# Setup tile by tile, normalisation and chain one round sooner, chain steps between evictions

### What is the reference?

```python
xn = layernorm(x)
q, k, v = xn @ Wq.T * 32 ** -0.5, xn @ Wk.T, xn @ Wv.T
g = log_sigmoid(xn @ Wg.T)
for t in range(1024):                      # for each batch row and head
    S = S * exp(g[t])[:, None] + k[t][:, None] * v[t][None, :]
    y[t] = q[t] @ S
attn = (layernorm(y) * gamma + beta) @ Wo.T
ffn = gelu(xn @ mxfp4(up_kernel) + up_bias) @ mxfp4(down_kernel) + down_bias
return x + attn + ffn
```

### Which lines change?

In the setup, ScalarE instead of VectorE makes the high halves of the first group's tiles, between the second and the third weight; the copies of the identity come after the statistics, under a semaphore of their own. ScalarE evicts two banks of round 0 before it starts on the first slice's quantisation, and each of round 0's three evictions waits for the low half of its weight. The normalisations of groups 1, 2, 3 go from rounds 1, 5, 9 to rounds 1, 4, 8, with the loads of x ahead of them. Each step of group 0's first-half chain moves one round ahead (states from round 15 to 14), while the second half's decays stay in round 15, now ahead of that round's v. In the list, the first gap shrinks from 3 to 1; R2 is cut into R2 (doubling) and R3 (whole chunk) with one Al piece between them; D of group 1 goes ahead of the states' matmuls, R1 of group 1 goes from behind LN to ahead of Y, and the second half's D goes ahead of the last Al.

```diff
-FIRST_GAP, STATES_GAP, NORM_GAP = 3, 4, 4
+FIRST_GAP, STATES_GAP, NORM_GAP = 1, 4, 4
...
-        queue += pieces("Ad", g, 1) + levels[:2] + [("R2", g, 1, 0)] + levels[2:]
-        queue += [("S", g, 0, 0)] if g else []
+        queue += pieces("Ad", g, 1) + levels[:1] + [("R2", g, 1, 0)] + levels[1:2] + [("R3", g, 1, 0)] + levels[2:]
+        queue.append(("S", g, 0, 0) if g else ("D", 1, 0, 0))
         queue += pieces("U", g, 1) + [("S", g, 1, 0)]
-        queue += [("D", g + 1, 0, 0), ("I", g + 1, 0, 0)] if more else []
-        queue += [("R1", g + 1, 0, 0)] if more and g else []
+        queue += [("D", g + 1, 0, 0)] if more and g else []
+        queue += [("I", g + 1, 0, 0), ("R1", g + 1, 0, 0)] if more else []
         queue += pieces("Y", g, 0) if g else [("gap", STATES_GAP, 0, 0)]
...
-            queue += [] if g else [("R1", 1, 0, 0)]
-            queue += pieces("Ad", g + 1, 0) + levels[:2] + [("R2", g + 1, 0, 0)] + levels[2:]
-            queue += [("D", g + 1, 1, 0), ("I", g + 1, 1, 0), ("R1", g + 1, 1, 0)] + pieces("U", g + 1, 0)
+            queue += pieces("Ad", g + 1, 0) + levels[:1] + [("R2", g + 1, 0, 0)]
+            queue += levels[1:2] + [("R3", g + 1, 0, 0)] + levels[2:3] + [("D", g + 1, 1, 0)] + levels[3:] + [("I", g + 1, 1, 0), ("R1", g + 1, 1, 0)] + pieces("U", g + 1, 0)
...
+NORM_ROUNDS = [1, 4, 8]
... SyncE
+                if r == 0:
+                    sp.wait_ge(ln_lo, 4)
+                    load_x(ORDER[1])
+                if dt == 2 and o + 2 < G:
+                    sp.wait_ge(ln_lo, 4 * (o + 2))
+                    load_x(ORDER[o + 2])
                 if dt == 0:
-                    if o + 1 < G:
-                        sp.wait_ge(ln_lo, 4 * (o + 1))
-                        load_x(ORDER[o + 1])
... ScalarE
                 act.wait_ge(proj, 4 * r + m + 1)
+                if r == 0:
+                    act.wait_ge(w_lo, 4 + m + 1)
...
-            for m in range(4):
+            for m in range(2):
+                high_halves(m, 0)
+            for j in range(NT):
+                act.wait_ge(ln_norm, j + 1)
+                nc.scalar.activation(hl[:, j, 0, :], nat[:, j, :], ACT.Copy).then_inc(ln_hi, 1)
+            for m in range(2, 4):
                 high_halves(m, 0)
...
-            quantise(0)
...
                 projected(r, 1)
+                if r == 0:
+                    quantise(0)
...
                 projected(r, 2)
+                if r == 14:
+                    for t in range(2):
+                        states_out(0, t)
...
-            for t in range(2):
-                states_out(0, t)
... VectorE
                 for j in range(NT):
-                    dve.wait_ge(ln_norm, 4 * n + j + 1)
-                    nc.vector.tensor_copy(hl[:, j, 0, :], nat[:, j, :]).then_inc(ln_hi, 1)
+                    if n:
+                        dve.wait_ge(ln_norm, 4 * n + j + 1)
+                        nc.vector.tensor_copy(hl[:, j, 0, :], nat[:, j, :]).then_inc(ln_hi, 1)
...
+            statistics(0, x_in, lambda j: 32)
             dve.wait_ge(id_in, 16)
-            chain.mark(nc.vector.tensor_copy(idb[:], idf[:]))
-            chain.mark(nc.vector.tensor_copy(idh[:], idf[:]))
-            statistics(0, x_in, lambda j: 32)
+            nc.vector.tensor_copy(idb[:], idf[:]).then_inc(id_ready, 1)
+            nc.vector.tensor_copy(idh[:], idf[:]).then_inc(id_ready, 1)
...
-                if r == 13:
+                if r == 12:
                     for t in range(2):
                         weights_out_in_block(0, t)
-                if r == 14:
+                if r == 13:
                     for i in range(2):
                         weights_out_levels(0, i)
                 codes_of(r)
                 scales_of(r + 1)
-                if r % DT == 1 and r // DT + 1 < G:
-                    n = r // DT + 1
+                if r in NORM_ROUNDS:
+                    n = NORM_ROUNDS.index(r) + 1
                     statistics(n, x_in, lambda j: 32 * (n + 1))
                     v_transposed(r)
                     normalise(n)
                 if r == 10:
-                    decays(0, 0)
+                    inverses(0, 0)
                 if r == 11:
-                    inverses(0, 0)
+                    levels_of_chain(0, 0)
                 if r == 12:
-                    levels_of_chain(0, 0)
+                    double(sets[0][:, 0], 0, 16)
+                    whole_chunk(0, 0)
                 if r == 13:
-                    rest_of_chain(0, 0)
-                if r == 14:
                     for i in range(2, 4):
                         weights_out_levels(0, i)
-                if r == 15:
+                if r == 14:
                     states(0, 0)
-                if r % DT != 1 or r // DT + 1 >= G:
-                    v_transposed(r)
-                if r == 11:
-                    in_block(0, 0)
                 if r == 15:
                     decays(0, 1)
+                if r not in NORM_ROUNDS:
+                    v_transposed(r)
+                if r == 9:
+                    decays(0, 0)
+                if r == 10:
+                    in_block(0, 0)
... TensorE
-                if r == 13 and m < 2:
+                if r == 12 and m < 2:
                     weights_in_block(0, m, n)
-                if r == 14 and n:
+                if r == 13 and n:
                     weights_levels(0, m)
-                if r == 15 and m < 2:
+                if r == 14 and m < 2:
                     chunk_states(0, m, n)
```

More of the change, by code:

```diff
@@ L245, in layer_kernel @@
         id_in = sem("id_in")
+        id_ready = sem("id_ready")
         c_in = sem("c_in")
@@ L465, in _ @@
             for r in range(ROUNDS):
-                n = r // DT + 1
                 scaled(r + 1)
-                if r % DT == 1 and n < G:
+                if r in NORM_ROUNDS:
+                    n = NORM_ROUNDS.index(r) + 1
                     scale_of(n)
@@ L760, in levels_of_chain @@
                 levels_of_16(g, hf)
-            def rest_of_chain(g, hf):
-                double(sets[g % 2][:, 0], hf, 16)
-                whole_chunk(g, hf)
             def weights_out_in_block(g, dt):
@@ L914, in _ @@
                 if kind == "R2":
-                    rest_of_chain(g, i)
+                    double(sets[g % 2][:, 0], i, 16)
+                if kind == "R3":
+                    whole_chunk(g, i)
                 if kind == "carry":
@@ L1094, in _ @@
             pe.wait_ge(id_in, 16)
-            pe.wait_ge(dve_step, 2)
+            pe.wait_ge(id_ready, 2)
             for j in range(NT):
```

### What did one profiled run look like?

How to read it: one execution, slowest core, us unless ns; L and a number is a source line. 1 busy time by engine, 2 the same in 40 slices (tenths; PEclk the granted TensorE clock), 3 DMA queues, 4 the chain that set the end, 5 groups by cost and what they waited for, 6 DMA issues and landing times.

```text
span 700.2 us, 27417 instructions
## 1 busy us (share of the span) xinstructions
PE 602.5 (86%) x12621; PEld 328.5 (47%) x12680; DVE 487.4 (70%) x808; ACT 230.0 (33%) x320; POOL 194.9 (28%) x150
## 2 busy tenths in 40 slices
PE   0799997998987978887689899987799988899987
PEld 0445443444444545444445455554455554455543
DVE  5778878689998793587697893589679159781041
ACT  3654543544233422323211223420133431123350
POOL 1125325233111202125141222540122254112162
PEclk9999999999999989999799999999999999999999
DMA  9562472610123041012312300340210020100012
GB/s 270 184 222 80 153 255 94 226 43 31 32 93 150 36 150 64 5 62 78 112 59 70 116 4 4 97 150 34 92 64 4 3 63 4 63 4 4 4 46 76
DMA packets 33315, 57.72 MB, mean 82 GB/s; under 512 B 4784, under 2 KB 13104, under 8 KB 32176
## 3 DMA queue, kind: packets, MB, share of 16 engines
q1 hardware_dynamic: 29792, 55.65, 23.3%
q10 hardware_dynamic: 3408, 0.32, 0.4%
HBM read 37.08 MB, written 18.87 MB: 80 GB/s over the span
## 4 chain that ended last, share of the span: by engine, by line
PE 51%; DVE 33%; issue 8%; POOL 4%; ACT 2%; DMA 2%; DVEq 0%; SPq 0%; POOLq 0%; ACTq 0%
PE acc L966 13%; PE two L952 13%; PE gla L1000 13%; PE gla L1065 3%; PE acc L978 3%; PE two L1065 3%; DVE qm L842 2%; DVE qblk L819 2%; DVE Qd L707 2%; DVE Kd L708 2%; DVE nat L654 2%; POOL hid L460 2%; DVE A L779 2%; DVE st L643 2%; DVE suf L681 2%
## 5 line engine op out<-in xcount | busy, mean ns | idle before, releaser
L487 POOL TENSOR_TENSOR hh<-hid,hh 128x512 f16<-128x512 f32 x64 | 78.3, 1223 | 317.3 <-ACT hh L614 317.3
L952 PE MATMUL two<-X,wup 128*128 128x512 f16 x512 | 122.1, 382 | 3.1 <-issue 3.1
L966 PE MATMUL acc<-wdn,hh 128*128 128x512 bf16 x453 | 114.1, 394 | 9.7 <-issue 9.2
L614 ACT ACTIVATE hh<-hid 128x512 f16<-128x512 f32 x64 | 40.3, 630 | 170.4 <-PE acc L966 170.3
L1065 PE MATMUL gla<-X,wT 128*128 128x512 f16 x384 | 90.5, 387 | 2.7 <-DVE nat L668 2.5
L1065 PE MATMUL two<-X,wT 128*128 128x512 f16 x384 | 88.1, 382 | 4.2 <-ACT set L540 2.7
L607 ACT ACTIVATE hid<-two,bup 128x512 f32<-128x512 f32 x64 | 44.0, 688 | 113.7 <-PE two L952 113.7
L966 PEld LDWEIGHTS acc<-wdn,hh 128*128 128x128 f16 x512 | 47.0, 100 | 53.3 <-issue 7.1
L952 PEld LDWEIGHTS two<-X,wup 128*128 128x128 bf16 x512 | 45.6, 98 | 53.0 <-issue 4.1
L460 POOL TENSOR_TENSOR hid<-ynT,qblk 128x1024 f32<-128x1024 f32 x16 | 31.5, 1971 | 134.9 <-DVE qblk L824 134.9
L1065 PEld LDWEIGHTS two<-X,wT 128*128 128x128 f16 x384 | 36.9, 99 | 48.0 <-ACT set L540 3.2
(11 more groups left out here) (142 smaller groups left out, 945.2 us busy)
## 6 DMA issues: line engine op xcount, KB each, us to landing
qkav_far<-set SPq DMA_DIRECT2D x8, 1024.0 KB, 6.3
wT<-qkav_far SPq DMA_DIRECT2D x8, 1024.0 KB, 5.7
nat<-in_L_attn_x_dram SPq DMA_DIRECT2D x8, 512.0 KB, 7.3
ynT<-in_L_ffn_up_kernel_dram SPq DMA_DIRECT2D x8, 512.0 KB, 4.1
ynT<-n_L_ffn_down_kernel_dram SPq DMA_DIRECT2D x8, 512.0 KB, 3.4
set<-qkav_far SPq DMA_DIRECT2D x4, 1024.0 KB, 5.4
nat<-in_L_attn_x_dram SPq DMA_DIRECT2D x16, 256.0 KB, 2.9
out_dram<-nat SPq DMA_DIRECT2D x16, 256.0 KB, 2.6
```

Source lines behind the costliest of these rows:

```text
L487: nc.gpsimd.tensor_tensor(hh[:, n % 2, 1, :], hid[:, n % 2, :], hh[:, n % 2, 0, :], ALU.subtract).then_inc(h_lo, 1)
L614: nc.scalar.activation(hh[:, n % 2, 0, :], hid[:, n % 2, :], ACT.Copy).then_inc(h_hi, 1)
L952: last = nc.tensor.matmul(two[f % 2][:], wup[:, t, f * P:(f + 1) * P], X[g % 2][:, b, t, :], start=(t == 0 and b == 0), stop=(t == DT - 1 ...
L966: last = nc.tensor.matmul(acc[j][:], hh[:, f % 2, b, j * P:(j + 1) * P], wdn[:, f, :], start=(f == 0 and b == 0), stop=(f == FT - 1 and b ...
```

### How long did it take before?

| | |
|---|---|
| time, median of 3 runs | 705.53 us (705.4 to 706.75) |
| profiled execution, its own time | 701.95 us |
| profiled execution, span | 700.2 us |
| mean granted TensorE clock (share of full) | 0.968 |
| TensorE matmul busy | 602.5 us (86%) |
| VectorE busy | 487.4 us (70%) |
| ScalarE busy | 230.0 us (33%) |
| GpSimd busy | 194.9 us (28%) |
| chain that ended last | TensorE 51%, VectorE 33%, issue 8%, GpSimd 4%, ScalarE 2%, DMA 2% |

### What was expected?

With TensorE busy 602.5 of 700.2 us, only part of its idle 98 us could be won back. Terms 0.5 + 2.5 + 4 + 2 + 7 + 1 = 17 us, taken as 16: 705.5 - 16 = 689.5 us, range 681 to 699.

### Faster or slower?

| | before | after |
|---|---|---|
| time, median | 705.46 us (704.2 to 706.75, 4 runs) | 680.86 us (678.29 to 683.55, 4 runs) |
| profiled execution, its own time | 701.95 us | 679.58 us |
| profiled execution, span | 700.2 us | 677.8 us |
| mean granted TensorE clock | 0.968 | 0.977 |

What follows compares the result with a forecast made beforehand.

Steps and rivals of the forecast that it cites:

- high halves on ScalarE: Setup: VectorE reaches the low halves sooner, shortening TensorE's first-transpose wait until 17.3 us; ScalarE's two remaining weights limit this to 0.5 us.
- the wait behind the first slice's quantisation: Setup: TensorE's 2.7 us wait for a ScalarE eviction goes, with two evictions put ahead of that quantisation; 2.5 us.
- the earlier normalisation: Rounds: normalising one round sooner removes TensorE's 3.3 us wait for GpSimd's low half, with a little more behind it; 4 us.
- A head start of VectorE at the list: End of the rounds: the states leave the last round, so the list starts with VectorE some microseconds ahead; 2 us.
- the heavy stretch is moved and not thinned: Rounds: VectorE's normalisation, then chain, is only moved, so its own stalls come again one round sooner; no separate size.
- The 8.0 us wait of TensorE for an eviction that stood behind group 1's level products: List: working these products before the outputs, where VectorE has idle time, shortens the wait for Ad's eviction; 7 us.
- perhaps 1 us off the waits for the in-block products: List: the splits shorten TensorE's waits for these products, 9.7 us in all, by perhaps 1 us.

### Why the direction was right and the size too small

The kernel became 24.6 us faster (ratio 0.9651, 0.9607 to 0.9696), and 16 were forecast. The main cause is the order of VectorE's work in the list of feed-forward and attention pieces; two edits of that order make nearly all of it. One cuts the chain step behind the second eviction of Al (the weights between blocks) in two, so that its first part, the doubling, runs between two evictions; with it the second half's decays go ahead of the last Al. This split gave 15.4 us (12.0 to 18.9) when it alone was put into the kernel before, and cost 9.2 us when it alone was taken out of the changed one; with only the decays put back the changed kernel took 680.8 us, which the runs cannot tell from its own 680.9, so the cut is what pays there. The other moves group 1's level products from behind group 0's layer norm to ahead of its outputs; it gave 7.1 us alone and cost 10.4 us when taken back. The changed setup and rounds with the old list gave 4.2 us (1.8 to 6.5). The three parts sum to 26.7 us alone, 2 us more than all together, which is within what the intervals allow. The shorter first gap and the earlier first decays of group 1 were not run by themselves.

Point by point:

- **Setup, 0.5 us for high halves on ScalarE, and 2.5 us for the wait behind the first slice's quantisation: right together.** Both waits shrank as argued: the first transposes start at 15.40 instead of 17.27 us and the 2.7 us wait for an eviction is gone. Part was given back: behind its wait for X until 21.2 us the first 24 projections take 7.03 us, later ones 5.34, and the granted clock of 20 to 40 us is 0.91, where it was 1.00 before. Round 1's first eviction ends 39.3 - 36.6 = 2.7 us sooner.
- **Rounds, 4 us for the earlier normalisation: wrong.** The 3.3 us wait for GpSimd's low half did go. But the normalisation is as long one round sooner, and it stands ahead of the next round's codes and v. TensorE's waits for v grew from 2.5 to 3.8 us, of which 2.5 us lie around the moved normalisation of round 4 and the other 1.4 us behind the moved inverses of round 10; for X it waits 4.4 instead of 3.8 us. Over 20 to 237 us its listed waits fell only from 17.3 to 14.6 us.
- **A head start of VectorE at the list, 2 us: not shown.** The list's first gelu comes 2.6 us sooner in all, and 2.7 us were already there in round 1, so the rounds added nothing to it. Setup and rounds with the old list gained 4.2 us (1.8 to 6.5); what exceeds the 2.6 us may be a head start, but lies within the interval. The prediction's own remark that the heavy stretch is moved and not thinned should have been applied to the normalisation too.
- **The 8.0 us wait of TensorE for an eviction that stood behind group 1's level products, 7 us: right.** It is gone, and the edit alone is worth 7.1 us (4.0 to 10.2), though in its trace the other two waits of the list grew by 3.2 us. With it undone in the changed kernel an 8.6 us wait is back, and the granted clock of the 20 us around it falls to 0.74 from 1.00; behind the wait, from 328 to 332 us, it is 0.50. The Trainium skill (TensorE: Matmul & The Clock Gate, section "What's actually happening") says that the throttled clock is the default and activity releases it; the trace agrees, with 0.50 behind the 8.6 us of idleness.
- **The split, "perhaps 1 us off the waits for the in-block products": this is the step that failed.** The term was put at 1 us and measured 15.4 us alone and 9.2 us undone. The prediction looked only at the named wait for the in-block products. It missed that VectorE stood idle between the first two Al evictions (1.63 us in the second half of group 2) while a chain step waited behind the second; that the third Al's eviction, and with it a bank, waited behind that step (5.8 us of TensorE's waits in all, in three half groups, a half group being the attention pieces of half a group's head columns); and that the next half's decays and in-block products stood behind it too. The split alone took 1.2 to 1.4 us of that idle time away in six of the seven half groups of the list, 7.5 us in all. It took the waits for Al out of TensorE's view and those for the in-block products from 9.7 to 2.0 us, and in one place the matmuls behind the wait ran in 1.67 instead of 2.84 us, at a granted clock of 1.00 instead of 0.51. The traces of the kernel before and of the split alone account for 9 of the 15.4 us.
- **In the changed kernel 7.1 us of waits for the in-block products remain**, against 2.0 us with the split alone. TensorE now comes to them sooner; that this is the reason was argued, not tried.

So 9 us were forecast for setup and rounds, where 4.2 were measured, and 8 us for the list, where the ratio of the whole to that part, 0.9651 / 0.9941, leaves some 20. By luck the errors partly cancelled; the larger one made the forecast too cautious.

### What carries over to other kernels?

When two engines hand tiles back and forth through two banks, look at both sides' idle time: the engine that is waited for may itself idle a few instructions earlier, and a step of its own chain put into that gap shortens every turn. Multiply such a small gap by the number of turns, and count the steps queued behind it, before calling it a term of 1 us. A step moved one round sooner in a stretch where the same engine is full brought its stall along here; what paid was moving a step to where that engine idles.

The Trainium skill (Perfetto Trace Analysis, section "Optimization Strategy") advises to find the gaps on the engine that limits a regime and what blocks it there. The trace agrees, with 5.8 us of TensorE's gaps put down to Al evictions; what made these evictions start sooner was found in a gap on the other engine.

### What did the runs show of the hardware?

Some of VectorE's instructions take longer while GpSimd subtracts beside them. In the rounds of the changed kernel the same operation, with the same form, takes two to three times as long. VectorE's timeline:

```profile
83.63 0.43 DVE L848 TENSOR_SCALAR qm<-qm 128x1024 uint16<-128x1024 uint16 x1
84.09 0.69 DVE L851 TENSOR_TENSOR qm<-qm,ynT 128x1024 bf16<-128x1024 bf16 x1
...
97.77 1.26 DVE L848 TENSOR_SCALAR qm<-qm 128x1024 uint16<-128x1024 uint16 x1
99.07 1.52 DVE L851 TENSOR_TENSOR qm<-qm,ynT 128x1024 bf16<-128x1024 bf16 x1
```

and GpSimd's:

```profile
95.81 7.89 POOL L453 TENSOR_TENSOR hl<-nat,hl 128x512 f16<-128x512 f32 x4 [2.44 <-DVE hl L672]
```

The four low halves run on GpSimd from 95.8 to 103.7 us. The first three of VectorE's instructions in that stretch keep their 0.42 us, but from 97.8 us on each takes some 0.83 us more (1.26 against 0.43, 1.52 against 0.69). This is part of why a normalisation, wherever it is put, holds up the round after it: its low halves slow the codes behind it. Group 1's level products pay it too: behind the layer norm, beside the low halves, they took from 326.45 to 336.03 us, 9.6 us, in the kernel before; ahead of the outputs, with GpSimd idle, from 297.96 to 303.96 us, 6.0 us. That the two engines get in each other's way was read from these overlaps; no kernel was made to isolate it.
